# A four-layer cross-attention and mixture chain: second routing and deep input norm placed in the attention streams, first routing done for all tiles at once, loops written out

**Trace summary.** The page is one execution under the profiler, slowest core; times in us unless marked ns, Lnnn a source line. Parts: engine busy times, 40 slices in busy tenths (PEclk is TensorE's granted clock), DMA queues, the critical chain, the costliest instruction groups (busy, mean ns, idle before and its releaser), DMA issues.

```text
span 3402.2 us, 92031 instructions
## 1 busy us (share of the span) xinstructions
PE 3070.7 (90%) x35892; PEld 1724.1 (51%) x35892; DVE 2030.8 (60%) x3906; ACT 1575.1 (46%) x2844; POOL 1491.1 (44%) x1269
## 2 busy tenths in 40 slices
PE   7949989599599999887999999999999999999996
PEld 4524435255344444454555555555555555555554
DVE  4742225355422222357777877777777777777784
ACT  2412225255122222255565656655656565555563
POOL 4714432022244444345544554454455454454541
PEclk9959989699699999898999999999999999999998
DMA  2013410000344445101112111111111211121111
GB/s 78 1 38 108 127 51 1 0 1 3 95 125 122 117 122 126 32 13 32 34 27 52 41 33 46 40 34 33 47 46 27 51 36 40 28 48 44 34 27 33
DMA packets 66672, 169.54 MB, mean 50 GB/s; under 512 B 14529, under 2 KB 34146, under 8 KB 57538
## 3 DMA queue, kind: packets, MB, share of 16 engines
q1 hardware_dynamic: 66242, 163.56, 19.1%
HBM read 110.49 MB, written 2.69 MB: 33 GB/s over the span
## 4 chain that ended last, share of the span: by engine, by line
PE 28%; DVE 11%; issue 6%; ACT 3%; DVEq 1%; DMA 1%; POOL 0%; SPq 0%; POOLq 0%; ACTq 0%
PE ps L989 6%; PE ps L1005 4%; PE ps L1052 3%; PE ps L1029 3%; DVE lmx L1216 2%; DVE arena L1211 2%; PE ps L1073 2%; DVE lsm L1226 2%; PE ps L1063 2%; PE ps L1103 2%; PE ps L996 2%; PE ps L1091 2%; DVE arena L1207 1%; PE ps L1095 1%; ACT arena L1156 1%
## 5 line engine op out<-in xcount | busy, mean ns | idle before, releaser
L1268 POOL TENSOR_TENSOR arena<-arena 128x512 f32<-128x512 f32 x384 | 488.1, 1271 | 779.1 <-DVE arena L1211 779.1
L1156 ACT ACTIVATE arena<-ps 128x512 f32<-128x512 f32 x960 | 561.1, 595 | 311.1 <-PE ps L996 144.7
L764 POOL TENSOR_TENSOR arena<-arena 128x512 f32<-128x512 f32 x280 | 354.3, 1265 | 403.8 <-PE ps L622 271.7
L743 DVE TENSOR_TENSOR arena<-ps,arena 128x512 f32<-128x512 f32 x280 | 193.7, 692 | 543.8 <-PE ps L616 543.8
L989 PE MATMUL ps<-arena 128*128 128x512 f32 x768 | 410.2, 616 | 53.3 <-DVE arena L1211 46.4
L1272 POOL TENSOR_TENSOR arena<-arena,rs 128x512 f32<-128x512 f32 x384 | 400.7, 1044 | 67.2 <-DVE rs L1195 67.2
L653 ACT ACTIVATE arena<-ps 128x512 f32<-128x512 f32 x280 | 167.2, 597 | 561.7 <-PE ps L614 561.7
L1182 DVE TENSOR_REDUCE n<-arena 128x8 f32<-128x512 f32 x384 | 256.7, 669 | 184.6 <-ACT arena L1128 184.1
L1128 ACT ACTIVATE arena<-ps 128x512 f32<-128x512 f32 x384 | 228.8, 596 | 233.9 <-PE ps L989 233.3
L614 PE MATMUL ps<-arena 128*128 128x512 f32 x560 | 288.8, 597 | 9.4 <-DMA arena<-cw_M 9.4
L616 PE MATMUL ps<-arena 128*128 128x512 f32 x560 | 287.5, 595 | 0.0
(11 more groups left out here) (190 smaller groups left out, 4813.5 us busy)
## 6 DMA issues: line engine op xcount, KB each, us to landing
arena<-arena SPq DMA_DIRECT2D x384, 128.0 KB, 2.5
arena<-cw_M SPq DMA_DIRECT2D x33, 768.0 KB, 5.9
arena<-cw_M SPq DMA_DIRECT2D x34, 512.0 KB, 6.1
arena<-cw_M SPq DMA_DIRECT2D x14, 1024.0 KB, 5.5
arena<-cw_M SPq DMA_DIRECT2D x41, 256.0 KB, 4.0
arena<-in_Wqkv SPq DMA_DIRECT2D x36, 256.0 KB, 3.8
arena<-in_M2gu SPq DMA_DIRECT2D x48, 128.0 KB, 2.0
arena<-in_M2dn SPq DMA_DIRECT2D x48, 64.0 KB, 2.0
```

What stands on the lines that cost most here:

```text
L764: pool.tensor_tensor(hid[:, st % 3, :], gup[:, st % 2, :], cwb[r][:, j * BT:(j + 1) * BT], ALU.mult).then_inc(s["hid"], 1)
L1156: act.activation(dst, src, ACT.Copy).then_inc(s["ring_ev"], 1)
L1268: pool.tensor_tensor(u, u, ww[:, k, :], ALU.add).then_inc(s["ad"], 1)
```

**Starting point.**

| | before |
|---|---|
| median of 3 runs | 3398.16 us |
| lowest, highest | 3397.38, 3400.37 us |
| the profiled execution's own time | 3403.99 us |
| its span | 3402.2 us |
| mean granted TensorE clock | 0.954 |
| busy: TensorE | 3070.7 us (90%) |
| busy: VectorE | 2030.8 us (60%) |
| busy: ScalarE | 1575.1 us (46%) |
| busy: GpSimd | 1491.1 us (44%) |
| instructions | 92031 |

**Task.**

```python
# x: (4, 512, 128) f32, ctx: (4, 77, 96) f32; every stage adds to x and reads its layer norm
x = x + xattn0(layernorm(x), ctx)      # 16 heads of 8, biases, clamp
x = x + moe0(layernorm(x))             # 8 experts, top 2, hidden 352
x = x + xattn1(layernorm(x), ctx)      # 8 heads of 64
x = x + rwkv_ffn(layernorm(x))
x = x + xattn2(layernorm(x), ctx)      # 16 heads of 64
x = x + moe2(layernorm(x))             # 64 experts, top 8, hidden 96
x = x + xattn3(layernorm(x), ctx)      # 8 heads of 64
x = x + deep(layernorm(x))             # 6 layers: local attention, then a gated FFN

def moe(xt):                           # routing, both mixtures
    scores = softmax(xt @ gate.T)      # over the experts
    w, idx = top_k(scores, K)
    w = w / (w.sum(-1, keepdims=True) + eps)
    cw = zeros((T, E)).at[arange(T)[:, None], idx].add(w)
    h = silu(einsum("td,ehd->teh", xt, W1)) * einsum("td,ehd->teh", xt, W3)
    return einsum("te,ted->td", cw, einsum("teh,edh->ted", h, W2))
```

**Modification.**

- First mixture: the routing loop over blocks is replaced by one routing of all 16 tiles; the norms of the four blocks use four PSUM banks, the combine weights have buffers of their own, and the normed input goes straight to where the experts read it.
- Second mixture: each block's norm and routing become slots of the third attention's stream, begun a turn after the block's residual add.
- Deep input norm: likewise slots of the last attention's stream; the rotary tables are made there too, one piece a unit.
- The experts' weights and the spread combine weights get semaphores of their own, and TensorE waits for the weights alone.
- The loops of the RWKV stage and of the deep stack are written out; norm statistics are double-buffered.

```diff
-        cwb = [room[:, r * TOK:(r + 1) * TOK] for r in range(WRING)]
+        kb0 = at_("kbd02")
+        cwb = [[room[:, r * TOK:(r + 1) * TOK] for r in range(WRING)],
+               [kb0[:, 0:TOK], kb0[:, TOK:2 * TOK], room[:, 0:TOK]]]
...
-        xtok = at_("xtok").rearrange("p (t d) -> p t d", t=NT)
+        stats = sb("stats", [128, 2, NT, 6])
+        mv = sb("mv", [128, 2, NT, 2])
+        var = sb("var", [128, 2, NT])
+        rstd = sb("rstd", [128, 2, NT])
+        xtok = at_("xtok").rearrange("p (a t d) -> p a t d", a=2, t=NT)
...
-            XS.append([("li", "at", f), ("s", 0, 0), ("ls", "at", f), ("o", -3, 0), ("pt", -2, 0), ("max", 0, 0),
-                       ("sub", 0, 0), ("w", -4, 0), ("lp", "at", f), ("norm", -1, 0), ("exp", 0, 0), ("la", "at", l),
-                       ("pt", -2, 1), ("lb", "at", l), ("add", -4, 0), ("q", n // 2, 0), ("sum", 0, 0), ("xn", "at", l)])
+            XS.append([("li", "at", f), ("s", 0, 0), ("ml", "from", 2), ("mi", "from", 0), ("ls", "at", f), ("o", -3, 0),
+                       ("pt", -2, 0), ("max", 0, 0), ("sub", 0, 0), ("ms", "from", 0), ("ma", "from", 1),
+                       ("r1", "from", 2), ("r2", "from", 3), ("r3", "from", 4), ("w", -4, 0), ("lp", "at", f),
+                       ("mp", "from", 0), ("norm", -1, 0), ("exp", 0, 0), ("rx", "from", 2), ("la", "at", l),
+                       ("pt", -2, 1), ("lb", "at", l), ("mb", "from", 1), ("mt", "from", 5), ("add", -4, 0),
+                       ("q", n // 2, 0), ("sum", 0, 0), ("xn", "at", l), ("mx", "from", 1), ("mc", "from", 5)])
+
+        follow = [{}, {}, {12: 0, 20: 1, 28: 2, 36: 3}, {10: 0, 12: 1, 16: 2, 20: 3}]
 
         def xwork(i):
 
             n, total = per[i], NB * per[i]
-            for turn in range(-n, total + 5):
+            for turn in range(-n, total + 10):
                 for kind, lag, k in XS[i]:
+                    if lag == "from":
+                        if turn - k in follow[i] and (i == 2 or kind in ("mi", "ms", "mp", "ma", "mb", "mx")):
+                            yield kind, follow[i][turn - k], 0
...
+                elif kind == "mi":
+                    pe.wait_ge(s["blk"], SLACK + NB * stage + u + 1)
+                    pe.wait_ge(s["xn"], SLACK + ln_no[NB * stage + NB + u])
+                    if i == 2:
+                        pe.wait_ge(s["cwT"], SLACK + NB + u)
+                    ln_pe_in(pe, ln_no[NB * stage + NB + u], x[:, block_of(u)], 4)
+                elif kind == "mb":
+                    ln_pe_back(pe, ln_no[NB * stage + NB + u], 4)
+                elif kind == "ml":
+                    pe.wait_ge(s["xn"], SLACK + ln_no[NB * stage + NB + u] + 1)
+                    for t in range(NT):
+                        mm = pe.matmul(ps[4][:, t * 64:(t + 1) * 64], xna[:, u * BT + t * TT:u * BT + (t + 1) * TT],
+                                       wgate[1][:, :], start=True, stop=True)
+                    mm.then_inc(s["r_mm"], 1)
+                elif kind == "mt":
+                    pe.wait_ge(s["cw"], SLACK + 1 + u + 1)
+                    for t in range(NT):
+                        mm = pe.transpose(ps[4][0:64, t * TT:(t + 1) * TT], cw[:, t, :], ident)
+                    mm.then_inc(s["cw_mm"], 1)
...
+                elif kind == "mx":
+                    act.wait_ge(s["ln_back"], SLACK + ln_no[NB * stage + NB + u] + 1)
+                    if i == 2:
+                        act.wait_ge(s["moe"], SLACK + 1)
+                        act.activation(xna[:, block_of(u)], ps[4][:, :], ACT.Copy).then_inc(s["xn"], 1)
+                    else:
+                        act.wait_ge(d[f"save{u}"], 16)
+                        act.activation(x[:, block_of(u)], ps[4][:, :], ACT.Copy).then_inc(s["xn"], 1)
+                        act.sem_inc(s["yblk"], 1)
+                elif kind == "rx":
+                    act.wait_ge(s["r_sub"], SLACK + 1 + u + 1)
+                    act.activation(prob[:, :, :], prob[:, :, :], ACT.Exp).then_inc(s["r_exp"], 1)
+                elif kind == "mc":
+                    act.wait_ge(s["cw_mm"], SLACK + NB + u + 1)
+                    act.wait_ge(s["cws_out"], SLACK + u)
+                    act.activation(cwT[:, :], ps[4][0:64, :], ACT.Copy).then_inc(s["cwT"], 1)
...
+        def route_dve(dve, b, part):
+
+            base = 11 + 15 * b
+            wide = rsum[:, :].unsqueeze(2).to_broadcast([128, NT, 64])
+            logits = ps[4][:, 0:NT * 64].rearrange("p (t e) -> p t e", t=NT)
+            if part == 1:
+                dve.wait_ge(s["r_mm"], SLACK + NB + b + 1)
+                dve.tensor_reduce(rsum[:, :], logits, AX.X, ALU.max).then_inc(s["route"], 1)
+                dve.wait_ge(s["route"], SLACK + base + 1)
+                dve.tensor_tensor(prob[:, :, :], logits, wide, ALU.subtract).then_inc(s["r_sub"], 1)
...
+                    if i == 3 and 2 <= u < 8:
+                        deep_tables(pool, u - 2)
...
+        def route0_pe(pe, stage):
+
+            pe.wait_ge(d["gate"], 32)
+            for b in range(NB):
+                pe.wait_ge(s["blk"], SLACK + NB * (stage - 1) + b + 1)
+                ln_pe_in(pe, NB * stage + b, x[:, block_of(b)], 4 + b)
+            for b in range(NB):
+                ln_pe_back(pe, NB * stage + b, 4 + b)
+            for b in range(NB):
+                pe.wait_ge(s["xn"], SLACK + NB * stage + b + 1)
+                for t in range(NT):
+                    mm = pe.matmul(ps[0][:, (NT * b + t) * E0:(NT * b + t + 1) * E0],
+                                   xna[:, b * BT + t * TT:b * BT + (t + 1) * TT], wgate[0][:, :],
+                                   start=True, stop=True)
+                mm.then_inc(s["r_mm"], 1)
+            pe.wait_ge(s["cw"], SLACK + 1)
+            for b in range(NB):
+                for t in range(NT):
+                    mm = pe.transpose(ps[4 + b][0:E0, t * TT:(t + 1) * TT], cw0[:, NT * b + t, :], ident)
+                mm.then_inc(s["cw_mm"], 1)
...
+        def route0_dve(dve, stage):
+            K, eps = MOE[0]["k"], MOE[0]["eps"]
+            for b in range(NB + 1):
+                if b < NB:
+                    ln_stats(dve, NB * stage + b, 4 + b)
+                if b:
+                    ln_apply(dve, NB * stage + b - 1, 3 + b)
+            n = NB * NT
+            logits = ps[0][:, 0:n * E0].rearrange("p (t e) -> p t e", e=E0)
+            wide = rsum0[:, :].unsqueeze(2).to_broadcast([128, n, E0])
+            dve.wait_ge(s["r_mm"], SLACK + NB)
+            dve.tensor_reduce(rsum0[:, :], logits, AX.X, ALU.max).then_inc(s["route"], 1)
+            dve.wait_ge(s["route"], SLACK + 1)
+            dve.tensor_tensor(prob0[:, :, :], logits, wide, ALU.subtract).then_inc(s["r_sub"], 1)
+            dve.wait_ge(s["r_exp"], SLACK + 1)
...
+            other = prob0[:, :, :].unsqueeze(2).to_broadcast([128, n, E0, E0])
+            own = prob0[:, :, :].unsqueeze(3).to_broadcast([128, n, E0, E0])
+            flat = lambda a: a.rearrange("p t e f -> p t (e f)")
+            dve.tensor_tensor(same, other, own, ALU.is_equal).then_inc(s["route"], 1)
+            dve.tensor_tensor(above, other, own, ALU.is_gt).then_inc(s["route"], 1)
+            dve.wait_ge(s["route"], SLACK + 5)
+            dve.tensor_tensor(flat(same), flat(same), C["early"].unsqueeze(1).to_broadcast([128, n, E0 * E0]),
+                              ALU.mult).then_inc(s["route"], 1)
+            dve.wait_ge(s["route"], SLACK + 7)
+            dve.tensor_tensor(flat(above), flat(above), flat(same), ALU.add).then_inc(s["route"], 1)
+            dve.wait_ge(s["route"], SLACK + 8)
+            dve.tensor_reduce(cw0[:, :, :], above, AX.X, ALU.add).then_inc(s["route"], 1)
...
         def moe_pe(pe, m, stage):
             c = MOE[m]
-            E = c["e"]
+            if m == 0:
+                route0_pe(pe, stage)
             pe.wait_ge(s["blk"], SLACK + NB * stage)
...
-                        pe.wait_ge(dring[m][r], loaded(m, st // NB))
+                        pe.wait_ge(dring[m][r], 32 * (st // NB // WRING) + 32)
...
-                    pool.wait_ge(dring[m][r], loaded(m, st // NB))
+                    pool.wait_ge(cring[m][r], loaded(m, st // NB))
...
+        def route0_sp(sp):
+            for b in range(NB):
+                sp.wait_ge(s["cwT"], SLACK + b + 1)
+                sp.dma_start(cw_dram[0][:, block_of(b)], cwT0[:, block_of(b)]).then_inc(d["cws"], 16)
+            sp.wait_ge(d["cws"], NB * 16)
+            for c in range(2):
+                for b in range(NB):
+                    moe_combine(sp, 0, c, b)
+
+        def route2_sp(sp):
+            for b in range(NB):
+                sp.wait_ge(s["cwT"], SLACK + NB + b + 1)
+                sp.dma_start(cw_dram[1][:, block_of(b)], cwT[:, :]).then_inc(d["cws"], 16)
+                sp.wait_ge(d["cws"], (NB + b) * 16 + 16)
+                sp.sem_inc(s["cws_out"], 1)
+                for c in range(2):
+                    moe_combine(sp, 1, c, b)
...
+            if m == 0:
```

(174 more changed lines are left out.)

234 lines of the change are left out of this document (56 added, 178 removed).

**Estimate beforehand.** Where the change acts, the prediction took chains, not an engine, to bound the kernel. Its terms, 26 + 39 - 9 + 14 - 4 + 15 + 9, gave 90 us saved: 3308 us expected, 8 times in 10 between 3278 and 3340.

**After the run.**

| | before | after |
|---|---|---|
| median | 3398.44 us | 3289.03 us |
| lowest, highest | 3397.38, 3400.37 us | 3286.76, 3289.36 us |
| span of the profiled execution | 3402.2 us | 3287.7 us |
| TensorE busy | 3070.7 us (90%) | 3019.7 us (92%) |
| instructions | 92031 | 86965 |

A forecast was written before the change was run, and what follows sets the result against it.

The forecast's parts named there:

- First mixture: Gap ahead of the first mixture's experts: four serial routing blocks become one batch of 36 us, 26 us saved.
- Second mixture: Gap ahead of the second mixture: three blocks hide in the third attention, 39 of 62.6 us saved, 9 back.
- Deep norm: Gap ahead of the deep stack: about 12 of 25.6 us stay, 14 saved, 4 back inside the last attention.
- Deep loop: Deep stack's loop: 3.7 us at each of four ends, 15 saved; register instructions and RWKV loop perhaps 9 more.
- The strongest counter-case: New slots: TensorE waits for late VectorE or GpSimd steps, 14 us per each of seven blocks, 3405 us; slower 0.03.

**Why the prediction was right in direction and 19 us short.**

The main cause of the 109 us is that serial norm-and-routing chains no longer stand between the stages. From the last residual add to the first combine product, the first mixture went from 63.3 to 40.3 us and the second from 62.6 to 20.8; the gap ahead of the deep stack went from 25.6 to 11.4. Net of what the attention streams grew by (10.3 and 3.2 us), that is about 65 us. Writing out the deep loop gave some 25 more, and 128-row score products in the first attention some 13; in the traces of the two kernels that stage shrank by 23. The first mixture's batch and the deep norm's slots were not run by themselves: their shares are differences between the two traces.

Timed again on another occasion, both kernels on one chip, the gain was 103 us (3287.9 against 3390.9): the kernel before scatters between 3382 and 3407 us, and all four of its times behind the 109 (3397 to 3400) lie high in that scatter, by chance or by the chip.

Outside the first attention the stages of the two traces shrank by 91.7 us together, where the forecast had 90. That they come so close is in part luck: the first mixture gave less than its term, the second mixture and the deep loop more.

- **First mixture, forecast 26 saved; 23.0 measured.** The chain was forecast as 12 for the norms, 5 to the logits, 10 for VectorE and 9 to the spread weights. The trace shows 12.4, 6.7, 9.4 and 11.7. The 32 logit products of 8 columns alone took 6.83 us, at a granted clock of 0.50. The spread weights still make their trip through DRAM, which TensorE's first products no longer wait for (they start at 200.7 us), so GpSimd is what waits, until 208.4.
- **Second mixture, forecast 39 saved and 9 given back; 41.8 and 10.3 measured.** With its routing put behind the stream again and all else kept, the gap came back to 67.4 us, the stream shrank by 10.5, and the kernel took 3318.3 us. So it is mainly the hiding of three blocks that pays. Of the 62.6 us of the gap before, the last block's norm to its logits and the way from there to the first product were to keep 10.3 and 17.7 less 5; they took 8.7 and 12.1. By that split the three hidden blocks gave 34.6 of the 41.8, and the last block's shorter way, with expert products no longer behind the spread weights (TensorE waited 4.8 us for them before), 7.2. The stream pays about 3.4 us for each of three hidden blocks, since TensorE is busy 39 of 40 us there either way.
- **Deep norm, forecast 14 saved and 4 given back.** The gap to the first VectorE work shrank by 14.2, the last attention grew by 3.2. The first row maximum came 12.2 us sooner, counted from the last add.
- **Deep loop, forecast 15 at its ends and up to 9 from register instructions and the RWKV loop; 27.1 between the two traces.** Written out alone, in the kernel before, it gave 23 to 25 us of time and 23.6 us in the trace. Four tiles across a loop's end fell from 78.4 to 74.0 us, four elsewhere from 74.7 to 74.0. The four ends, 3.7 us each, are about 15 of the 27.1, as forecast; the turns gave the other 12, more than their term. The RWKV stage gave 1.8.
- **The step that missed: the first attention, forecast 0.** The sum took the stage as untouched, though the change widens its score products from 64 to 128 rows. Those products cost no more at full speed (1.20 us for four against 1.30). What they change is how long TensorE runs at the lower of its two levels after the waits around a block's norm: about one unit (one group of four score products and what goes with it) or none, where the 64-row form takes two or, in the profiled trace, ten from 45 to 100 us. A unit lasts 5.3 us at the lower level and about 3.0 at the upper. From 45 us on that trace has twelve slow units and the changed kernel's about three, so the nine or so further ones are most of the 22.7 us. Alone in the kernel before, the edit gave 13 us (3375.0 against 3388.2); taken out of the changed kernel, on one chip, it cost 12.7 (3300.6 against 3287.9). Of the forecast's gap of 19 us this term is 13 by the medians and all by the traces; the other terms were off by a few microseconds each, in both directions.
- **The strongest counter-case, TensorE standing at slots whose VectorE step is late, did not come.** The third attention grew by 10.3 us, about the work added, and not by tens of microseconds.

The granted clock of the records would have led astray here: the windows of the kernel before between 45 and 100 us read 1.00 while four score products took 2.42 us, and TensorE was busy the whole time.

The Trainium skill, page "TensorE: Matmul & The Clock Gate", section "What's actually happening", says that the array's resting state is half rate and that activity releases it. The trace agrees in part: it has two durations, 2.42 and 1.30 us, for the same four products, and the longer one after a pause; but from 45 to 100 us of the kernel before TensorE was busy for all 55 us and the longer duration stayed, so being busy did not by itself release it. The same page, section "Seeing it yourself", warns that the recorded clock events are not fully to be trusted; the 1.00 beside 2.42 us is such a case.

Why the 64-row form takes longer to come back is not settled: the runs show that the rows matter, not by what rule. Nor is it shown why the 64-row form once has ten slow units (first attention until 191 us) and once two (178 us). Chance is the likelier reason, rather than the other edits of the change: the times of both kernels with 64 rows fall into two groups some 12 us apart (3299 to 3301 and 3312 to 3313 for the changed kernel with 64 rows put back, 3382 to 3391 and 3398 to 3407 for the kernel before, each on one chip). The trace of the changed kernel with 64 rows, which has two slow units at a time, belongs to an execution of its lower group (3298.9 us); the trace of the kernel before with ten belongs to an execution of 3404.0 us, and that of the same kernel with the deep loop written out, also with ten, to 3374.2, high among its times of 3355 to 3377. The kernel before has no trace from its lower group.

**What to carry to other kernels.**

Where a short serial chain stands between two stages, price the gap itself, from the last instruction of one stage to the first of the next, and look for a stream ahead of it into which all but the last block's share can move: three of four blocks hidden, with a shorter way for the last, gave 41.8 us of 62.6 for 10.3 of added stream. A loop around a stream of engines that wait for each other can cost time at each end (here 3.7 us, with TensorE waiting for VectorE), which can be read off the spacing of one recurring instruction. And read every edit of a diff against the speed at which the matmuls ran in that stage, by their durations: a stage in which TensorE is busy the whole time may be running at half its speed.

**What the runs showed of the hardware that was not expected.**

- With a contraction over 64 partitions in place of 128, TensorE fell to its lower level after a wait of 1.76 us that it passed at the upper one with 128: granted 0.60 in the ten microseconds from the end of that wait, against 0.98 with 128 rows, in two runs that differ in nothing else.
- Executions of one kernel scatter by it: with 64 rows the kernel before took 3382 to 3407 us, with 128 rows and no other change 3371 to 3380, on the same chip.
- Straight code for 96 tiles in place of a loop over 80 turns cost no time of its own: with that edit alone the deep stack took 1750.2 us in place of 1773.8, and the instruction queue moved 4.72 MB in place of 4.92.
